# Attention outputs: the copy out of PSUM to ScalarE, the reciprocal kept on VectorE, the product to GpSimd, and a new order of turns

### Which function is being tuned?

```python
xn = layernorm(x)                                  # x: (8, 1024, 256)
Q, K, V = heads(xn @ wq.T), heads(xn @ wk.T), heads(xn @ wv.T)   # 16 heads of 16
scores = causal(rope(Q) @ rope(K).T / sqrt(16))
attn = softmax(scores) @ V
s = merge(attn) @ wo
g = silu(ffn(xn))                                  # silu(x wg) * (x wu), down projection
out = x + s * g
```

### What does the change do?

In all groups but the last, ScalarE copies the transposed outputs from M0 to a new SBUF tile `on`; VectorE takes the reciprocals of the sums from that copy; GpSimd multiplies. TensorE writes M0 again after ScalarE's copy, no longer after VectorE's product. The transposed maxima go to columns 256 to 383 of M0 instead of 0 to 127, so the second output tile's transpose no longer waits for the negation; instead the negation waits for that transpose, and ScalarE's eviction of that tile for the negation. The order of turns and the places of most pieces change as well. The last group keeps the old `normalise`.

```diff
-        ORDER = "EMEMEEMMEMEMMEMEMEEMEEMEMEMEMEMMEMEM"
+        ORDER = "EMEMEMEMEMEMEEMEMEMMEMEMEMEMEMEMEMEM"
...
-            V_AT = (9, 14, 16, 23, 26, 30, 33, TURNS + 1, TURNS + 4, TURNS + 6)
+            V_AT = (9, 12, 16, 23, 27, 30, 35, TURNS + 1, TURNS + 4, TURNS + 6)
...
-            TAKE1, OUT1, NORM1 = 3, 17, 8
-            TAKE0, OUT0, NORM0 = 7, 20, 9
-            MAXT, NEG, SPLIT_AT = 27, 12, 12
-            HALVE, ADD = (0, 5), (7, 17)
-            TR, EV, WO, MUL = (7, 29), (4, 16), (11, 35), (5, 17)
+            TAKE1, OUT1, NORM1 = 3, 18, 14
+            TAKE0, OUT0, NORM0 = 8, 21, 14
+            MAXT, NEG, SPLIT_AT = 25, 12, 10
+            HALVE, ADD = (0, 7), (8, 17)
+            COPY, SCALE = (11, 9), (17, 12)
+            TR, EV, WO, MUL = (7, 26), (4, 13), (15, 33), (8, 16)
...
+                def scale_output(step, c):                      # GpSimd
+                    b, g = step
+                    if g == 0 and b > 1:
+                        pool.wait_ge(t_lo.sem, t_lo.after((b - 2, (c + 1) * CT - 1)))
+                    pool.wait_ge(o_copy.sem, o_copy.after(step, c + 1))
+                    pool.wait_ge(o_rec.sem, o_rec.after(step, c + 1))
+                    pool.tensor_tensor(an[b % 2][:, c * CT:(c + 1) * CT, g * GH * DK:(g + 1) * GH * DK].rearrange("p q (h e) -> p q h e", e=DK),
+                                       on[:, c].rearrange("p (q h v) -> p q h v", q=CT, h=GH)[:, :, :, 0:DK],
+                                       rec[:, c].rearrange("p (q h) -> p q h", h=GH).unsqueeze(3).to_broadcast([P, CT, GH, DK]),
+                                       ALU.mult).then_inc(o_norm.sem, 1)
...
+                def invert_sums(step, c):                       # VectorE
+                    dve.wait_ge(o_norm.sem, o_norm.after(earlier(step, 1), c + 1))
+                    dve.wait_ge(o_copy.sem, o_copy.after(step, c + 1))
+                    dve.reciprocal(rec[:, c], on[:, c].rearrange("p (r v) -> p r v", v=VW)[:, :, DK]).then_inc(o_rec.sem, 1)
...
                         if n == NORM1 and prev:
-                            normalise(nth(step, -1), 1)
+                            invert_sums(nth(step, -1), 1)
                         if n == NORM0:
-                            normalise(step, 0)
+                            invert_sums(step, 0)
                         if n == NEG and ahead(step, 1):
-                            negate_max(dve, ps, keep, nth(step, 1), M0)
+                            if output_tiles(step)[1]:
+                                dve.wait_ge(t_tr.sem, t_tr.after(output_tiles(step)[1]))
+                            negate_max(dve, ps, keep, nth(step, 1), M0, D)
...
+                def copy_output(step, c):                       # ScalarE
+                    act.wait_ge(o_norm.sem, o_norm.after(earlier(step, 1), c + 1))
+                    act.wait_ge(o_pe.sem, o_pe.after(step, c + 1))
+                    act.activation(on[:, c], ps[:, M0, :], ACT.Copy).then_inc(o_copy.sem, 1)
...
                             if u == EV[i] and tiles[i]:
+                                if i == 1:
+                                    act.wait_ge(mx_neg.sem, mx_neg.after(nth(step, 1)))
                                 take_tile(tiles[i], M0)
...
-                def transpose_output(step, c, tile=None):       # TensorE
+                def transpose_output(step, c, tile=None, freed=o_copy):
                     if c == 0:
-                        pe.wait_ge(o_norm.sem, o_norm.after(earlier(step, 1)))
+                        pe.wait_ge(freed.sem, freed.after(earlier(step, 1)))
...
-                    pe.wait_ge(o_norm.sem, o_norm.after(step, c))
+                    pe.wait_ge(freed.sem, freed.after(step, c))
...
                         if n == TR[1] and tiles[1]:
-                            if ahead(step, 1):
-                                pe.wait_ge(mx_neg.sem, mx_neg.after(nth(step, 1)))
-                            else:
-                                pe.wait_ge(o_norm.sem, o_norm.after(step, 1))
+                            pe.wait_ge(o_copy.sem, o_copy.after(step, 1))
                             transpose_tile(tiles[1], M0)
...
                         if n == MAXT and ahead(step, 1):
-                            pe.wait_ge(o_norm.sem, o_norm.after(step, 1))
-                            transpose_max(pe, ps, keep, nth(step, 1), M0)
+                            pe.wait_ge(o_copy.sem, o_copy.after(step, 1))
+                            transpose_max(pe, ps, keep, nth(step, 1), M0, D)
```

More of the change, by code:

```diff
@@ L828, in join_max, with transpose_max, negate_max @@
                       op=ALU.max).then_inc(keep["mx_join"].sem, 1)
-def transpose_max(pe, ps, keep, step, bank):
+def transpose_max(pe, ps, keep, step, bank, at=0):
     pe.wait_ge(keep["mx_join"].sem, keep["mx_join"].after(step))
-    pe.matmul(ps[0:GH * QB, bank, 0:P], keep["mxa"][step[1] % 2][:, :], keep["ident"][:, :],
+    pe.matmul(ps[0:GH * QB, bank, at:at + P], keep["mxa"][step[1] % 2][:, :], keep["ident"][:, :],
               start=True, stop=True).then_inc(keep["mx_t"].sem, 1)
-def negate_max(dve, ps, keep, step, bank):
+def negate_max(dve, ps, keep, step, bank, at=0):
     dve.wait_ge(keep["mx_parts"].sem, keep["mx_parts"].after(earlier(step, 1)))
     dve.wait_ge(keep["mx_t"].sem, keep["mx_t"].after(step))
-    dve.tensor_scalar(keep["mneg"][:, :], ps[0:GH * QB, bank, 0:P], -1.0 / MAX_UNIT, None, ALU.mult).then_inc(keep["mx_neg"].sem, 1)
+    dve.tensor_scalar(keep["mneg"][:, :], ps[0:GH * QB, bank, at:at + P], -1.0 / MAX_UNIT, None, ALU.mult).then_inc(keep["mx_neg"].sem, 1)
 def split_max(pool, keep, held, step):
@@ L890, in attention_phase @@
         ot = sb("ot", [P, 2, CH], F32)
+        on = sb("on", [P, 2, CH], F32)
         rec = sb("rec", [P, 2, CT * GH], F32)
@@ L906, in attention_phase @@
         pv_pe, o_act, o_pe = stage("pv_pe", NSTEP), stage("o_act", 2), stage("o_pe", 2)
-        o_rec, o_norm = stage("o_rec", 2), stage("o_norm", 2)
+        o_copy, o_rec, o_norm = stage("o_copy", 2), stage("o_rec", 2), stage("o_norm", 2)
         o_ld = [sem(f"o_ld{c}") for c in range(HALVES)]
@@ L1123, in group @@
                             mask(step, diag_units.index(u))
+                        if u == SCALE[1] and prev:
+                            scale_output(nth(step, -1), 1)
+                        if u == SCALE[0]:
+                            scale_output(step, 0)
                         for i in range(2):
@@ L1241, in _ @@
             def _(act):
-                for s in (expo, o_act, t_ev, t_out):
+                for s in (expo, o_act, o_copy, t_ev, t_out):
                     s.start(act)
@@ L1289, in group @@
                             take_output(step, 0)
+                        if u == COPY[1] and prev:
+                            copy_output(nth(step, -1), 1)
+                        if u == COPY[0]:
+                            copy_output(step, 0)
                 def last_group(step, prev):
@@ L1431, in last_group @@
                         if u == OUT1_LAST:
-                            transpose_output(prev, 1, output_tiles(prev)[1])
+                            transpose_output(prev, 1, output_tiles(prev)[1], freed=o_norm)
                         if u == OUT0_LAST:
-                            transpose_output(step, 0)
+                            transpose_output(step, 0, freed=o_norm)
                     for s in range(NSTEP):
@@ L1437, in last_group @@
                             times_v(step, s)
-                    transpose_output(step, 1)
+                    transpose_output(step, 1, freed=o_norm)
                 over_groups(group, last_group)
```

### What did one profiled run look like?

One profiled execution on the slowest core, in us unless ns is written; L12 is line 12 of the kernel. 1 busy time (PEld: TensorE's weight loads), 2 busy tenths in 40 slices (PEclk: granted clock), 3 DMA queues, 4 the chain that ended last, 5 costly groups with the idle time before them and its releaser, 6 DMA issues.

```text
span 1234.0 us, 29795 instructions
## 1 busy us (share of the span) xinstructions
PE 1188.0 (96%) x10707; PEld 550.2 (45%) x10707; DVE 1003.0 (81%) x1221; ACT 843.3 (68%) x1062; POOL 602.1 (49%) x935
## 2 busy tenths in 40 slices
PE   5999999999999899999999999999999999999997
PEld 3566565565555333334334433443344333443333
DVE  6666666667777599999999999999999998999943
ACT  4544554554453577778788878888788878787884
POOL 6756656665654223343455344544454345534554
PEclk8999999999999799999999999999999999999999
DMA  9755455476632411431333314323243133331222
GB/s 271 174 166 166 144 167 161 144 197 159 183 118 94 123 45 48 105 92 45 96 87 96 96 45 113 84 83 96 57 122 100 45 97 87 96 96 45 71 70 86
DMA packets 157887, 134.79 MB, mean 109 GB/s; under 512 B 49473, under 2 KB 142145, under 8 KB 157761
## 3 DMA queue, kind: packets, MB, share of 16 engines
q1 hardware_dynamic: 157760, 133.08, 38.2%
HBM read 72.61 MB, written 50.33 MB: 100 GB/s over the span
## 4 chain that ended last, share of the span: by engine, by line
PE 59%; issue 3%; ACT 2%; DVE 1%; DMA 1%; POOL 0%; SPq 0%; ACTq 0%; DVEq 0%; POOLq 0%
PE ps L1345 22%; PE ps L1328 13%; PE ps L794 12%; PE ps L1375 4%; PE ps L802 3%; PE ps L1359 3%; ACT pr L1257 2%; PE ps L1367 2%; DVE mxp L818 1%; PE ps L833 1%; DMA qs<-mp 1%; SPq L861 0%; ACT ot L1264 0%; DVE yt L1195 0%; POOL ah L1099 0%
## 5 line engine op out<-in xcount | busy, mean ns | idle before, releaser
L818 DVE TENSOR_REDUCE mxp<-ps 128x2 f32<-128x1024 f32 (+2 forms) x576 | 684.1, 1222 | 67.0 <-PE ps L794 40.3
L1257 ACT ACTIVATE pr<-ps 128x1024 f32<-128x1024 f32 x576 | 570.2, 1032 | 160.9 <-PE ps L1328 153.8
L1345 PE MATMUL ps<-pr,vt 128*32 128x512 f32 (+3 forms) x3072 | 315.6, 498 | 1.2 <-ACT ot L1264 0.7
L1089 POOL TENSOR_SCALAR_AFFINE_SELECT pr<-pr 128x256 f32<-128x256 f32 (+1 forms) x448 | 192.3, 450 | 125.3 <-ACT pr L1257 124.1
L1328 PE MATMUL ps<-qs,ks 50*128 50x512 f16 (+3 forms) x1536 | 226.1, 330 | 13.8 <-PEq L254 3.7
L794 PE MATMUL ps<-ks,qs 48*128 48x512 f16 (+2 forms) x1792 | 226.0, 305 | 7.4 <-DVE mxp L818 3.4
L849 POOL TENSOR_SCALAR mp<-mneg 32x128 f16<-32x128 f32 x32 | 9.2, 288 | 315.3 <-issue 315.3
L1328 PEld LDWEIGHTS ps<-qs,ks 50*128 50x128 f16 x1536 | 64.5, 93 | 211.3 <-issue 202.3
L674 PE MATMUL ps<-xTh,wguT 128*128 128x512 f16 x384 | 145.8, 380 | 1.2 <-ACT vs L558 1.1
L674 PE MATMUL ps<-xTl,wguT 128*128 128x512 f16 x384 | 145.5, 379 | 0.0
L794 PEld LDWEIGHTS ps<-ks,qs 48*128 48x128 f16 x1792 | 81.3, 94 | 138.5 <-issue 120.1
(11 more groups left out here) (101 smaller groups left out, 1291.1 us busy)
## 6 DMA issues: line engine op xcount, KB each, us to landing
v_d<-vs SPq DMA_DIRECT2D x16, 1024.0 KB, 5.3
vt<-v_d SPq DMA_DIRECT2D x32, 512.0 KB, 4.1
xs<-in_L_attn_x SPq DMA_DIRECT2D x16, 512.0 KB, 4.5
q_parts_d<-parts SPq DMA_DIRECT2D x16, 512.0 KB, 3.0
k_parts_d<-parts SPq DMA_DIRECT2D x16, 512.0 KB, 3.1
gate_d<-gs SPq DMA_DIRECT2D x16, 512.0 KB, 3.2
qs<-q_parts_d SPq DMA_DIRECT2D x64, 128.0 KB, 3.1
ks<-k_parts_d SPq DMA_DIRECT2D x64, 128.0 KB, 3.1
```

Source lines behind the costliest of these rows:

```text
L818: dve.tensor_reduce(dst, ps[:, slot:slot + 2, :].rearrange("p t (n s) -> p (t n) s", s=w), axis=AX.X, op=ALU.max).then_inc(keep["max_dve"] ...
L1089: pool.affine_select(out=blk, in_=blk, compare_op=ALU.is_ge, fill=0.0, base=0, pattern=[[0, 2], [0, len(hs)], [1, P]], channel_multiplier= ...
L1257: act.activation(probs(step, s).rearrange("p (t j) s -> p t j s", t=2)[:, :, hs[0]:hs[-1] + 1, 0:w], ps[:, slot:slot + 2, 0:w * len(hs)].r ...
L1345: ins = pe.matmul(ps[VW * j:VW * (j + 1), O0, lo - c * CH:CH], vt[g % 2][:, kb, j, :], probs(step, s)[:, j, at:at + w], start=first, stop= ...
```

### What were the times without the change?

| | |
|---|---|
| runs, median (lowest to highest) | 1234.82 us (1233.82 to 1236.88) |
| profiled execution, own time | 1235.78 us |
| its span | 1234.0 us, mean granted TensorE clock 0.989 |
| busy: TensorE / VectorE / ScalarE / GpSimd | 96% / 81% / 68% / 49% |
| mean DMA rate | 109 GB/s |

### Did it help?

The kernel now needs 1.2% less time.

The changed kernel takes 1220.72 us (median of four runs, 1220.54 to 1222.58) against 1235.03 us of the kernel before (median of four runs): ratio 0.9883, 95% interval 0.987 to 0.9897, 14.3 us less. The span of its profiled execution is 1219.1 us, mean granted clock 0.992 (before 0.989).

A forecast was written before the change was run, and what follows sets the result against it. It took TensorE as nearly full and following VectorE's slots, the four engines nearly balanced. 31 groups x 0.45 us = 14 us, so 1234.8 - 14 = 1221 us, 8 times in 10 between 1203 and 1240 us.

The forecast's parts named there:

- The product freed half of its 0.85 us per group: Attention groups: taking the normalising product off VectorE saves 0.85 us per group, about half (0.45 us) gained, 14 us over 31.
- TensorE followed VectorE: Attention scores: 555 VectorE reductions lost only 60.7 us waiting for scores, so scores were mostly ready and VectorE set TensorE's slots.
- ScalarE takes the two copies, mostly for nothing: ScalarE per group: two 602 ns copies add 1.2 us, to 21.5 us; most fits in about 4.8 us of waiting.
- the other side's mechanism: ScalarE copies between exponentials delay TensorE's bank reuse 0.3 us each, nothing won: 18.6 us more, 1253 us; slower overall 0.22.
- GpSimd off the path: GpSimd per group: two products at 727 ns add 1.45 us, to 13.0 us, without being on the path.
- TensorE leaves little room: TensorE, busy 24.7 of 25.0 us per group, keeps the same work, so only about half of VectorE's 0.85 us is gained.

### Why the time came out as predicted, and the reason given did not

**The main cause.** The kernel gains 14.3 us because TensorE waits about 1.1 us per group instead of 1.5 us, by the estimate from the time between starts, with another 0.1 us from other neighbours. What does it is a combination: the new order and places, together with the offload and the free quarter of the bank. As placed here, no part does it alone. The offload with the old order and places took 1260.3 us, the new order with the normalising left on VectorE 1256.1 us, the whole but with the maxima in the first quarter 1244.9 us, against 1235.0 us before and 1220.7 us with all of it.

**The product freed half of its 0.85 us per group: this step failed.** The prediction read from the mean idle time of the reductions that TensorE followed VectorE, and gave 31 x 0.45 = 14 us to VectorE's lost product. Leaving the product out of 23 groups of the kernel before (which then use stale values), with nothing else moved, gave 1236.8 us against 1235.1 us, ratio 1.0009 (0.9997 to 1.002). The product had stood in a gap: without it VectorE idles 0.5 to 0.7 us at the same spot, until TensorE has written the next scores. Before, those scores were written by 806.33 us, the product had ended at 806.27, the reduction ran to 807.60 and TensorE used the banks again at 807.74. So TensorE did wait for VectorE there, but for a reduction that waited for TensorE's own scores; the product was not in that chain. The table read for the prediction had a sign of this: the 62 reductions of the 128x8 form, the two right behind the products in each group, had 12.7 us of idle time with the product still there, 10.2 us of it for TensorE. The mean over 555 reductions hid it. The 14 us was therefore the right number by luck, from a wrong term; the new order, which the prediction left without a price, is part of what earned it.

**VectorE's time does count in the new order.** There the maxima follow one another without a gap around the transposes (five reductions in one stretch of 6.01 us). With the new order and the normalising on VectorE, leaving the product out of 23 groups lowered the time from 1256.1 to 1239.9 us. So the same 0.85 us cost nothing in the old order and 0.70 us per group in the new one. Adding two useless products per group to the changed kernel's VectorE points the same way: 1241.4 us where they stood apart and 1261.3 us where they stood back to back behind the 15th maximum, against 1220.7 us. These two do not measure the place alone: back to back, the second product ran beside GpSimd's and took 0.85 us instead of 0.42.

**Nor is VectorE's time all that the new order needs.** The new order with the product left out of 23 groups still took 1239.9 us, and its groups without the product last 25.0 us, as in the kernel before; those of the changed kernel last 24.5 us. The rest, some 14 us by the estimate for all groups, came with what the change also does: reciprocals at a later and quiet place, and the second tile's transpose ahead of the negation. How it divides between these two was not measured.

**ScalarE takes the two copies, mostly for nothing: right only with the new places.** The size was right (597 ns a copy, 21.5 us per group, as forecast). In the changed kernel no row of TensorE's waits for ScalarE exceeds 4.8 us in 800 us. With the old order the copies delayed the exponentials that release TensorE (27.0 us of such waits in 800 us, 4.5 us before), and the kernel lost 25.7 us. That was the other side's mechanism in the prediction (1253 us), and it was real there, where a copy stood just ahead of an exponential that TensorE needed. Other places for the copies in the old order were not tried.

**GpSimd off the path: right.** Its products took 622 ns each where 727 was assumed, and it waits 60.6 us for their reciprocals.

**TensorE leaves little room: right.** Its busy time, 98.9% of the stretch before and 99.8% after, could not tell how much. The Trainium skill, "Trainium Kernel Development and Optimization", Performance Expectations, calls matmul busy time a bad metric for how close a kernel is to its roofline, since matmuls are pipelined; the traces agree, with some 1.5 us of waiting in a group of 25.0 us behind a busy share of 98.9%.

### What carries over to other kernels?

Before crediting time taken off an engine, look at the instruction right behind the one removed: if it already waits for another engine, the saving may come to nothing where it stands, as here, and may need a new order to collect it. Take offload and order as one change; tried singly, the halves of a gain can both be losses. Where a full engine hides its waits, compare the time between starts of like neighbours. When work is put back to test a theory, read how long it took there before dividing by it.

### What did the runs show that was not expected?

The same VectorE work of twice 0.42 us per group cost nothing in the old order and 0.70 us per group in the new one. In the run with the two useless products back to back, a VectorE product with both inputs in SBUF took 0.42 us in the 30 cases in which it ran alone, and 0.84 us or more in the 30 cases in which GpSimd's product ran beside it. And moving 128 columns within a PSUM bank, with the waits that go with it, was worth 24.2 us at these places, since it took the negation out of TensorE's way.
